# Expert layer in three parts of 64 rows, two outputs side by side, and DVE's waits for weights moved

## The edit

The 192 features now lie in three parts, each of 128 rows: rows 0 to 127, rows 64 to 191, and rows 128 to 191 with rows 0 to 63 below them. Every part of 64 features thus stands once in the upper and once in the lower half of the rows. `pair` multiplies three parts of 64 rows for each of an expert's two outputs; one output uses the upper 64 rows of the array and the other the lower 64, in alternation. The transposes before the experts make three tiles in place of two, for the third of which six plain matmuls with the identity are used; ACT empties two and DVE one. The gate takes 128 and 64 rows.

DVE waits for the loads of the second attention (and makes `b_q` and `count_of`) at the first `token_sum`, for `vals_set` at the first `v`, and for the loads of the first attention at the first `weigh0`. A memset of pad columns goes, with the wait for it.

The list is new throughout. At the front the steps of the first attention move by a few places. In batch 0's experts, `z.0.4-6` and `z.0.7`, which stood apart with tiles of the attention between them, become one `z.0.4-7`; the end of the list keeps the order of batch 1's experts.

```diff
@@ PLAN, batch 0's experts and the end
-add1.0.2 up1.0.3 tile.4.5.5-6 tile.5.4.1-2 add1.0.3 tile.4.5.7-8 drain.4.9-11 leave.4.5 y_copy.1.1.1 tile.5.4.3-6 z.0.4-6 tile.5.4.7-8 next8.5.7-8
-pick.5 found.5 hits.5 enter.5.5 tile.5.5.0 z.0.7 up1.0.4 add1.0.4 tile.5.5.1 fold.0 tile.5.5.2-4 spare.48 tile.5.5.5-8 drain.5.9 y_norm.1.1.1
-drain.5.10-11 leave.5.5 y_copy.1.1.2 y_norm.1.1.2 up1.0.5 add1.0.5 turn_att.1.1 proj.1.1 stats.3.1 norm.3.1 up1.0.6 add1.0.6 up1.0.7 add1.0.7 spare.79
-turn.3.1 finish.0 spare.63 gate1.1 z.1.0-3 logits1.1 route1.1 up1.1.0 add1.1.0 up1.1.1 add1.1.1 up1.1.2 add1.1.2 up1.1.3 add1.1.3 z.1.4-7 up1.1.4
+up1.0.2 add1.0.2 tile.4.5.5 up1.0.3 tile.5.4.1 tile.4.5.6 tile.5.4.2 tile.4.5.7-8 spare.73 add1.0.3 drain.4.9-11 leave.4.5 tile.5.4.3 y_copy.1.1.1
+tile.5.4.4-8 next8.5.7-8 pick.5 z.0.4-7 found.5 hits.5 enter.5.5 up1.0.4 add1.0.4 tile.5.5.0 y_norm.1.1.1 tile.5.5.1-4 fold.0 tile.5.5.5-8
+drain.5.9-11 leave.5.5 y_copy.1.1.2 y_norm.1.1.2 turn_att.1.1 spare.79 proj.1.1 stats.3.1 norm.3.1 up1.0.5 add1.0.5 up1.0.6 add1.0.6 up1.0.7 add1.0.7
+turn.3.1 spare.63 gate1.1 finish.0 z.1.0-3 logits1.1 route1.1 up1.1.0 add1.1.0 up1.1.1 add1.1.1 up1.1.2 add1.1.2 up1.1.3 add1.1.3 z.1.4-7 up1.1.4
...
+        thirds = [[xT[:, b, 0, :], xT[:, b, 1, :], att[:, b].rearrange("p c d -> p (c d)")[:, 0:TP]] for b in range(NB)]
...
+            def thirds_out(i, b):                       # ACT
+                for k in (0, 2):
+                    p = filled(act, "turn", i, b, k)
+                    out_of(act.activation(thirds[b][k], p[:, 0:TP], ACT.Copy), "turn", i, b, k)
...
+            def turn_thirds(i, b):                      # PE
+
+                for k in range(3):
+                    p = bank("turn", i, b, k)
+                    for c in range(3):
+                        cols = slice(c * P, (c + 1) * P)
+                        if k < 2:
+                            mm = pe.transpose(p[:, cols], xhat[:, b, c, k * TH:k * TH + P], ident[:])
+                        else:
+                            pe.matmul(p[0:TH, cols], xhat[:, b, c, P:D], ident[:], start=True, stop=True, tile_position=(0, 0))
+                            mm = pe.matmul(p[TH:P, cols], xhat[:, b, c, 0:TH], ident[:], start=True, stop=True, tile_position=(0, TH))
+                    full(mm, "turn", i, b, k)
+
+            def pair(weights, b, low, high):
+
+                both = [(64 * n, bank(*key), key) for n, key in enumerate((low, high))]
+                for k in range(3):
+                    for r, p, key in both:
+                        mm = pe.matmul(p[:, 0:T], weights[r:r + TH, k, :], thirds[b][k][r:r + TH, 0:T], start=(k == 0), stop=(k == 2),
+                                       tile_position=(r, 0))
+                        if k == 2:
+                            full(mm, *key)
...
             def z_step(b, e):
                 pe.wait_ge(sem("experts_in", e), 32)
-                for f in range(2):
-                    p = bank("z", b, e, f)
-                    for kc in range(2):
-                        mm = pe.matmul(p[:, 0:T], w_z[:, e, kc, f * P:(f + 1) * P], xT[:, b, kc, 0:T], start=(kc == 0), stop=(kc == 1))
-                    full(mm, "z", b, e, f)
+                pair(w_z[:, e], b, ("z", b, e, 0), ("z", b, e, 1))
...
+            def third_out(i, b):                        # DVE
+                p = filled(dve, "turn", i, b, 1)
+                out_of(dve.tensor_copy(thirds[b][1], p[:, 0:TP]), "turn", i, b, 1)
...
                 if name == "image":
                     image()
-                    dve.wait_ge(sem("vals_set"), 1)
-                    dve.wait_ge(sem("lg0_set"), 1)
-                    loaded(dve, "att0")
-                    loaded(dve, "att1")
-                    dve.tensor_scalar(b_q[:], b_qk[:, 0:NG], 0.25 * TINY, None, ALU.mult).then_inc(sem("b_q_ready"), 1)
-                    step(dve.tensor_scalar(count_of[:, 0:8], iota8[:], -1.0, NEAR - 1.0, ALU.mult, ALU.add))
-                    step(dve.memset(count_of[:, 8:9], float(NEAR)))
...
                 elif name == "token_sum":
+                    if args[1] == 0:
+                        dve.wait_ge(sem("lg0_set"), 1)
+                        loaded(dve, "att1")
+                        dve.tensor_scalar(b_q[:], b_qk[:, 0:NG], 0.25 * TINY, None, ALU.mult).then_inc(sem("b_q_ready"), 1)
+                        step(dve.tensor_scalar(count_of[:, 0:8], iota8[:], -1.0, NEAR - 1.0, ALU.mult, ALU.add))
+                        step(dve.memset(count_of[:, 8:9], float(NEAR)))
                     means(*args)
-                    if args[1] == 0:
-                        dve.memset(scores[HF:P, 0, :, T + 1:SW], 0.0).then_inc(sem("gaps_set"), 1)
...
                 elif name == "v":
+                    if args == [0, 0]:
+                        dve.wait_ge(sem("vals_set"), 1)
                     values(*args)
                 elif name == "weigh0":
                     b, g = args
+                    if b + g == 0:
+                        loaded(dve, "att0")
```

More of the change, by code:

```diff
@@ L44 @@
 HF = D // 2
+TH = D // 3
 NH, HD = 12, 16
@@ L110 @@
 PLAN = """
[L111 to L138, removed]
@@ L139 @@
-tile.4.5.0-1 spare.40 tile.5.3.4-8 leave.5.3 route1.0 up1.0.0 tile.4.5.2 add1.0.0 up1.0.1 tile.4.5.3 add1.0.1 tile.4.5.4 up1.0.2 enter.5.4 tile.5.4.0
-add1.0.2 up1.0.3 tile.4.5.5-6 tile.5.4.1-2 add1.0.3 tile.4.5.7-8 drain.4.9-11 leave.4.5 y_copy.1.1.1 tile.5.4.3-6 z.0.4-6 tile.5.4.7-8 next8.5.7-8
-pick.5 found.5 hits.5 enter.5.5 tile.5.5.0 z.0.7 up1.0.4 add1.0.4 tile.5.5.1 fold.0 tile.5.5.2-4 spare.48 tile.5.5.5-8 drain.5.9 y_norm.1.1.1
-drain.5.10-11 leave.5.5 y_copy.1.1.2 y_norm.1.1.2 up1.0.5 add1.0.5 turn_att.1.1 proj.1.1 stats.3.1 norm.3.1 up1.0.6 add1.0.6 up1.0.7 add1.0.7 spare.79
@@ L143 @@
-turn.3.1 finish.0 spare.63 gate1.1 z.1.0-3 logits1.1 route1.1 up1.1.0 add1.1.0 up1.1.1 add1.1.1 up1.1.2 add1.1.2 up1.1.3 add1.1.3 z.1.4-7 up1.1.4
+image stats.0.0 norm.0.0 stats.0.1 turn.0.0 norm.0.1 spare.2 qk.0.0.0-5 spare.0 scores0.0.0 v.0.0 weigh0.0.0 turn.0.1 scores0.0.1 values0.0.0
+weigh0.0.1 qk.0.1.0 y_copy.0.0.0 scores0.0.2 weigh0.0.2 values0.0.1 qk.0.1.1-2 y_norm.0.0.0 y_copy.0.0.1 y_norm.0.0.1 values0.0.2 y_copy.0.0.2
+qk.0.1.3-4 y_norm.0.0.2 turn_att.0.0 qk.0.1.5 proj.0.0 stats.1.0 v.0.1 norm.1.0 scores0.1.0 spare.7 token_sum.1.0 spare.6 turn.1.0 spare.4 route0.0
@@ new lines @@
+scores0.1.1 spare.3 spare.9 weigh0.1.0-1 values0.1.0 y_copy.0.1.0 scores0.1.2 weigh0.1.2 y_norm.0.1.0 up0.0.0-5 values0.1.1 down0.0.0 gate0.0
+down0.0.1-2 add0.0 stats.2.0 y_copy.0.1.1 values0.1.2 y_norm.0.1.1 y_copy.0.1.2 y_norm.0.1.2 norm.2.0 turn_att.0.1 turn.2.0 proj.0.1 stats.1.1
+spare.10 norm.1.1 qk.1.0.0-5 token_sum.1.1 turn.1.1 enter.0.0 route0.1 v.1.0 part.0.0.4 spread1.0 part.0.4.4 part.0.8.1 leave.0.0 enter.1.0 spare.8
+part.1.0.4 part.1.4.4 enter.0.1 part.1.8.1 leave.1.0 tile.0.1.0-3 enter.2.0 tile.0.1.4-8 leave.0.1 spare.82 up0.1.0-5 enter.0.2 tile.0.2.0-8 leave.0.2
@@ new lines @@
+gate0.1 part.2.0.4 enter.1.1 tile.1.1.0-8 enter.0.3 leave.1.1 down0.1.0-2 add0.1 stats.2.1 part.2.4.4 spare.32 spare.67 tile.0.3.0-3 spare.19
+tile.0.3.4-7 spare.16 spare.5 tile.0.3.8 enter.1.2 leave.0.3 tile.1.2.0-3 spare.39 norm.2.1 part.2.8.1 enter.0.4 spare.28 tile.1.2.4 spare.18 turn.2.1
+spare.86 leave.2.0 tile.0.4.0-2 tile.1.2.5 enter.2.1 tile.1.2.6-8 leave.1.2 qk.1.1.0 tile.0.4.3-4 tile.2.1.0 qk.1.1.1-5 tile.0.4.5 spare.46 enter.1.3
+spare.85 v.1.1 tile.0.4.6 tile.2.1.1 spare.1 tile.0.4.7 spare.11 spare.36 tile.2.1.2 spare.49 spare.83 tile.2.1.3-8 leave.2.1 tile.1.3.0-1 enter.3.0
@@ new lines @@
+tile.0.4.8 tile.1.3.2-7 part.3.0.4 spread1.1 spare.52 spare.37 enter.2.2 tile.2.2.0 next8.0.7 spare.94 next8.0.8 pick.0 part.3.4.4 part.3.8.1 spare.80
+found.0 hits.0 spare.21 spare.89 tile.1.3.8 leave.1.3 enter.0.5 spare.57 tile.0.5.0 leave.3.0 enter.4.0 part.4.0.4 spare.25 spare.42 tile.0.5.1
+tile.2.2.1-8 leave.2.2 tile.0.5.2 enter.1.4 tile.0.5.3 tile.1.4.0-1 enter.3.1 tile.0.5.4 spare.38 tile.0.5.5 tile.1.4.2 tile.0.5.6 tile.3.1.0 spare.24
+tile.1.4.3 spare.60 tile.0.5.7-8 spare.91 enter.2.3 tile.1.4.4-5 tile.3.1.1-3 tile.1.4.6-8 spare.84 spare.44 drain.0.9-11 leave.0.5 part.4.4.4
@@ new lines @@
+spare.14 part.4.8.1 leave.4.0 spare.55 spare.13 spare.92 next8.1.7 spare.20 next8.1.8 y_copy.1.0.0 pick.1 found.1 spare.12 hits.1 enter.1.5 tile.2.3.0
+tile.1.5.0 tile.3.1.4-5 enter.5.0 part.5.0.4 tile.3.1.6 spare.15 tile.3.1.7 spare.31 tile.3.1.8 leave.3.1 tile.1.5.1 tile.2.3.1 spare.87 part.5.4.4
+part.5.8.1 leave.5.0 tile.2.3.2-8 leave.2.3 spare.35 tile.1.5.2 spare.90 spare.64 spare.27 enter.4.1 tile.4.1.0-3 tile.1.5.3 tile.4.1.4-6 spare.45
+tile.4.1.7-8 leave.4.1 tile.1.5.4-5 enter.2.4 tile.2.4.0 spare.75 tile.1.5.6-7 spare.78 tile.1.5.8 drain.1.9 spare.29 spare.58 enter.3.2 tile.3.2.0-3
@@ new lines @@
+drain.1.10 tile.3.2.4-7 spare.62 spare.81 drain.1.11 tile.2.4.1-7 y_norm.1.0.0 tile.2.4.8 spare.43 next8.2.7 leave.1.5 y_copy.1.0.1 y_norm.1.0.1
```

(66 more changed lines are left out.)

## What the kernel has to compute

```python
h = tokens(x)                                  # Hilbert-ordered patches, 3 levels, [2, 256, 192]
h = concatenate([h, txt], axis=1)              # 288 tokens of 192 features, batch of 2
h = h + taylor_attention(layernorm(h))
h = h + expert_of_sequence(layernorm(h))       # top 1 of 3, 192 -> 768 -> 192
h = h + topk_attention(layernorm(h))           # 12 heads, the 115 largest of 288 scores per row
x = layernorm(h)
w = top2(softmax(gelu(x @ w1 + b1) @ w2 + b2)) # 8 token experts
z = gelu(einsum('bsh,ehd->bsed', x, down_w) + down_b)   # 192 -> 256, the layer of this change
moe = einsum('bseh,bse->bsh', einsum('bsed,edh->bseh', z, up_w), w)
h = h + layer_norm(x + moe, gamma, beta)
```

## The kernel as it stood

| | before |
|---|---|
| time, median of 3 runs | 370.36 us (369.5 to 373.66) |
| profiled execution, its own time | 370.2 us |
| its span | 368.4 us |
| mean granted clock of TensorE | 0.973 |
| PE busy | 319.5 us (87%) |
| weight loads busy | 262.1 us (71%) |
| DVE busy | 246.8 us (67%) |
| ACT busy | 197.8 us (54%) |
| POOL busy | 122.8 us (33%) |
| first expert layer, PE L1138 | 128 instructions, 32.1 us |

### Its profile

One profiled execution on the slowest core, in us unless ns is written; L12 is line 12 of the kernel. 1 busy time (PEld: TensorE's weight loads), 2 busy tenths in 40 slices (PEclk: granted clock), 3 DMA queues, 4 the chain that ended last, 5 costly groups with the idle time before them and its releaser, 6 DMA issues.

```text
span 368.4 us, 7661 instructions
## 1 busy us (share of the span) xinstructions
PE 319.5 (87%) x2624; PEld 262.1 (71%) x2624; DVE 246.8 (67%) x856; ACT 197.8 (54%) x530; POOL 122.8 (33%) x292
## 2 busy tenths in 40 slices
PE   1979589898989999999989997878898897889991
PEld 1856467687758777879777787777777775678871
DVE  5880618458145753899888988796898985473525
ACT  3213035238202279837977786769886569335320
POOL 6782200010015132687453563734462130031001
PEclk9999899999998899999999999899998999999998
DMA  6419000004000400000000000048000000000000
GB/s 188 103 11 272 3 2 2 0 3 130 2 0 1 125 7 2 0 4 0 3 0 2 4 2 2 1 142 203 2 3 1 3 1 2 2 1 26 0 0 24
DMA packets 9454, 11.74 MB, mean 32 GB/s; under 512 B 3124, under 2 KB 7558, under 8 KB 9414
## 3 DMA queue, kind: packets, MB, share of 16 engines
q1 hardware_dynamic: 8902, 11.02, 11.1%
q0 software_dynamic: 512, 0.22, 0.6%
HBM read 10.79 MB, written 0.44 MB: 30 GB/s over the span
## 4 chain that ended last, share of the span: by engine, by line
PE 47%; DVE 30%; issue 7%; ACT 7%; POOL 6%; DMA 1%; SPq 0%; DVEq 0%; POOLq 0%; ACTq 0%
PE banks L1138 6%; PE banks L942 6%; PE banks L886 5%; DVE work L1514 5%; PE banks L953 4%; PE banks L1148 4%; DVE below L1536 4%; PE banks L1039 3%; PE banks L1025 3%; DVE ps L1569 3%; DVE score_store L1494 2%; DVE sq L1391 2%; ACT signs L749 2%; PE banks L919 2%; DVE score_store L1277 2%
## 5 line engine op out<-in xcount | busy, mean ns | idle before, releaser
L886 PE MATMUL banks<-ident 128*128 128x128 f32 x622 | 85.4, 288 | 0.0
L749 ACT ACTIVATE signs<-score_store,bracket 128x288 bf16<-128x288 f32 x138 | 71.8, 523 | 20.1 <-DVE bracket L1507 13.4
L886 PEld LDWEIGHTS banks<-ident 128*128 128x128 f32 x622 | 78.8, 201 | 5.1 <-issue 3.9
L605 POOL TENSOR_SCALAR var<-moments 128x3 f32<-128x3 f32 x10 | 3.0, 297 | 137.7 <-DVE moments L1327 137.6
L614 POOL TENSOR_TENSOR work<-score_store,work 128x288 f32<-128x288 f32 x36 | 27.3, 764 | 35.0 <-DVE work L1514 34.4
L1569 DVE SCALAR_TENSOR_TENSOR ps<-score_store,thr,es 128x288 f32<-128x288 f32 x54 | 28.7, 552 | 12.5 <-ACT es L720 9.7
L728 ACT ACTIVATE psT<-banks 128x384 f32<-128x384 f32 x54 | 25.8, 485 | 16.7 <-PE banks L1085 15.9
L1085 PE MATMUL banks<-ident,ps 128*128 128x128 f32 x162 | 27.3, 287 | 8.3 <-DVE ps L1569 7.8
L1138 PE MATMUL banks<-xT,score_store 128*128 128x288 f32 x128 | 32.1, 408 | 0.0
L1085 PEld LDWEIGHTS banks<-ident,ps 128*128 128x128 f32 x162 | 17.9, 142 | 15.3 <-DVE ps L1569 13.4
L1138 PEld LDWEIGHTS banks<-xT,score_store 128*128 128x128 f32 x128 | 24.1, 190 | 6.5
(11 more groups left out here) (220 smaller groups left out, 580.9 us busy)
## 6 DMA issues: line engine op xcount, KB each, us to landing
score_store<-in_w_z SPq DMA_DIRECT2D x8, 192.0 KB, 5.1
score_store<-in_w_u SPq DMA_DIRECT2D x8, 192.0 KB, 6.3
w_qk<-in_w_qk SPq DMA_DIRECT2D x2, 576.0 KB, 5.3
score_store<-in_w_up SPq DMA_DIRECT2D x4, 288.0 KB, 3.8
score_store<-in_w_dn SPq DMA_DIRECT2D x2, 576.0 KB
score_store<-in_rows SPq DMA_DIRECT2D x1, 640.0 KB, 7.8
score_store<-in_rows SPq DMA_DIRECT2D x2, 256.0 KB, 3.0
score_store<-in_rows SPq DMA_DIRECT2D x1, 512.0 KB, 4.2
```

The source lines that it names most:

```text
L749: act.activation(signs[:, n % 2, :], scores[:, b, at, 0:T], ACT.Sign, scale=-1.0, bias=bracket[:, b, 0, 0, at:at + 1], accum_out=bracket[: ...
L886: pe.matmul(banks[:, 7, 2 * D:2 * D + P], ident[:], ident[:], start=True, stop=True)
```

## Expected

The prediction took the path that sets the end as the bound, with the middle bound by DVE and ACT in turn: 370.4 - 2.6 - 3.9 - 1.5 - 2.0 + 0.5 + 1.0 = 361.9 us, range 358.0 to 366.5.

## Timing with the edit

New time over old: 0.9689, so faster.

The kernel after takes 363.05 us (median of 4, 359.41 to 368.16), the kernel before beside it 372.01 us. The ratio is 0.9689, 95% interval 0.9593 to 0.9784. The profiled execution of the kernel after is its slowest, 368.16 us: TensorE's granted clock stood at 0.50 from about 28 to 45 us in it, so its first 45 us are not compared.

What follows compares the result with a forecast made beforehand.

Steps and rivals of the forecast that it cites:

- The wait at the start: Kernel start: without DVE's wait for the second attention's last load, DVE begins earlier and all that follows shifts, about -2.6 us.
- The experts of batch 1: Eight experts wholly on the chain: 12 half-row instructions run two at once, 0.48 us less per expert, -3.9 us.
- way to the other side: Expert layer: row groups do not overlap, an expert takes 2.9 us, end at 374 to 376 us; no separate chance given.
- Three experts of batch 0: Batch 0's experts at 295.99 to 302.02 us, on the chain: the same overlap of two row groups saves 1.5 us.
- The table loads: ACT at z.0.4-7 in one piece: two table loads of 1.28 us leave the chain, -2 us after some loss.
- The third tile: Before batch 1's experts: the third transposed tile and ACT's second copy of it cost about +0.5 us.
- What the middle swallows or the new list misplaces: Middle, bound by DVE and ACT in turn, may swallow gains, or the new list misplace them: about +1 us.

## Afterwards

### Why the prediction was right, and which terms were mis-sized

The forecast was 361.9 us from 370.4 us, a ratio of 0.977; measured were 363.05 us and 0.9689 (0.9593 to 0.9784). The gain is 9.0 us between the medians, 11.6 us by the ratio, and its main cause is the moved wait of DVE: with it alone the kernel took 365.13 us against 369.73 us, ratio 0.9872 (0.9784 to 0.9960). The second is the expert layer in pairs of 64-row passes: alone it took 366.95 us, ratio 0.9931 (0.9880 to 0.9981). Both together with the list of before took 362.41 us, 0.9759 (0.9674 to 0.9843).

**The wait at the start, forecast at -2.6 us.** Right in its mechanism, too small. Before, DVE stood 6.16 us for the second attention's loads, which landed at about 37 us, while the image stage was through at about 35. With the waits moved it is 3.40 us from the image stage's last matmul pair to the first transpose, instead of 6.89. The forecast counted DVE's delay from the end of that last pair. But this pair is batch 1's, and the first transpose needs only batch 0, whose last pair ended at 34.35 us: DVE took up its result at 37.90 us, 3.5 us late, and does so 0.04 us behind it now. That is the mis-sized term. The forecast also left out what the idle time did to PE: after 4.09 us of nothing the granted clock fell from 1.00 to 0.68 in the mean of 4 us, that is, to its lower level of 1.2 GHz for most of them, and six transposes took 1.49 instead of 0.83 us. To the first score matmul the gain was 4.15 us. The Trainium skill, "TensorE: Matmul & The Clock Gate", the section "What's actually happening", lets the array fall from 2.4 to 1.2 GHz after idling; the trace agrees.

**The experts of batch 1, forecast at -3.9 us.** Right in its mechanism, slightly too large: eight experts took 11.84 us where they took 15.52, 3.68 us less. Of these, 0.4 us are given back by the matmuls right behind the two groups of experts (1.51 instead of 1.31 us behind the second); from the start of batch 1's first expert to the end of the kernel it is 35.21 us instead of 38.47, 3.3 us less. That it is the two row groups working at once, and not a cheaper pass, was shown by putting both outputs into the same 64 rows with every instruction kept, though on wrong weights for the second output: eight experts then took 23.48 us and the kernel 384.67 us. The Trainium skill, "TensorEngine Tiling (Array Packing)", "Key Properties", says that tiles of the array load weights and multiply in parallel; the trace agrees, with one instruction every 0.125 us against 0.24 us. The exact alternation in the program is not what does it: with three passes of one output behind three of the other, four experts still took 6.4 to 6.6 us, since PE started the other group's instructions ahead of their turn. The forecast's way to the other side, no overlap, was priced at 374 to 376 us; its own terms sum to 370.4 - 2.6 + 7.8 + 2.9 - 2.0 + 0.5 + 1.0 = 378.0 us, and 384.67 us was measured, with all eight experts of batch 0 on the chain (11.17 and 11.85 us) and not three.

**Three experts of batch 0, forecast at -1.5 us.** With the three parts alone they took 4.57 us instead of 6.03 on the chain, as computed, but the stretch that they lie in shrank by 1.07 us (21.37 to 20.30). The other 0.4 us are lost at ACT: the two outputs of an expert now end together, so that ACT has two gelus to do behind PE's last matmul, and from there to the exponentials it is 2.24 us instead of 1.84. In the profiled execution of the kernel after these experts are not on the chain of that stretch at all; DVE is.

**The table loads, forecast at -2 us.** Too large. Two loads of 1.28 us did go. With the last expert of batch 0 moved to the others and nothing else, the stretch shrank by 1.05 us (20.29 to 19.24): the moved expert's 1.46 us on PE now stands before the exponentials, where earlier it was done while ACT worked. The forecast took an order of work out of ACT's chain without asking whose chain it enters. With the whole new list the stretch is 18.80 us in the kernel after, 1.5 us less than with the list of before.

**The third tile, forecast at +0.5 us.** From the last normalisation to the gate it is 3.27 us instead of 2.81 in the runs with the third tile and the list of before: right. In the kernel after it is 3.55 us, and the gate's own matmuls take 1.35 us instead of 1.18, together 0.9 us.

**What the middle swallows or the new list misplaces, forecast at +1 us.** Right in size, and the new list has it at one place. From the start of batch 1's last value matmuls to the last layer norm's second and third normalisation the chain is 12.06 us long in the kernel after, and 12.05 us in the run that differs from it only in the order of an expert's passes; with the list of before, or with that list and one expert moved, it is 10.69 to 10.82 us, in five kernels, the kernel before among them. The new list puts the second layer of an expert of batch 0 behind this stretch instead of into it. PE then stands 1.18 us for DVE before the transposes, the granted clock falls to 0.50 from 318 to 320 us, and six spare matmuls, which the new list has between the transposes and the projection, take 1.49 us at it. No run parts the missing expert from the spare matmuls. These 1.4 us take back the 1.5 us that the list gained just before, and nothing of the new list is to be seen in the times: 363.05 us with it, 362.41 us without, ratios of 0.9689 and 0.9759 with intervals that overlap.

The clock also fell behind batch 1's gate in some runs: 24 matmuls took 3.65 us with the three parts alone, and 3.85 us with both parts and the list of before, instead of 2.29 us. In the kernel after they took 2.29 us, so this is no part of its account; why it comes in those runs stays open. Elsewhere such spells differ from one execution to the next and spread the times over some 9 us for the kernel after (mean granted clock 0.980 at 359.41 us, 0.952 at 368.16 us). In its profiled execution the spell from 28 to 45 us puts the first score matmul at 53.65 us, where it stands at 46.56 us in the run with the other order of passes.

The errors were opposite in sign: the wait gave 4.6 us instead of 2.6, the 64-row passes with their third tile 2.8 us instead of 4.9, and the new list about nothing instead of 1 us net (2 us for the table loads, less 1). The time was met because they nearly cancel, which is luck. The two parts' 7.4 us and the 9.0 us of the medians differ by less than the kernel before's own medians (372.01 and 369.73 us).

### What to carry to other kernels

An early wait for data that is wanted much later can cost twice on the critical path, once as idle time and once in the clock of the matmuls behind it; put each wait where its data is first read. Where an input of 192 features pads two passes to 128 rows, three passes of 64 rows in two row groups at once save about a fifth of the time (four experts took 6.02 instead of 7.76 us), as long as PE is what the stretch waits for. Removing a piece from one engine's chain is worth its length only less what the moved work adds to the chain of another. A list that is reordered for one stretch should be read in the next one too: here it gained 1.5 us in one and lost 1.4 us in the other.

### What the runs showed of the hardware that was not expected

PE does not keep strictly to program order between row groups: with six instructions of one group ahead of six of the other, the trace starts the second group's between the last two of the first (at 338.60, 338.71 and 338.85 us), and 48 instructions take 6.42 us, not the 11.64 us that they take when all use the same rows.

The granted clock fell without a long idle time too: in the kernel after PE stood 0.57 and then 1.18 us between 315 and 317.5 us, and from 318 to 320 us the clock was at 0.50, though PE was busy throughout.

A load of ACT's table cost its 1.28 us and next to nothing around it. In the timeline of the kernel before it begins 0.02 us behind the gelu ahead of it, and the exponential follows 0.01 us behind it:

```profile
302.05 0.50 ACT L770 ACTIVATE zT<-banks,b_z 128x288 f32<-128x288 f32 x1 [0.47 <-PE banks L1138]
302.57 1.28 ACT L720 ACT_TABLE_LOAD   x1
303.86 0.54 ACT L720 ACTIVATE es<-score_store,nbias 128x288 f32<-128x288 f32 x1
```
